# Another order of the setup's jobs, and the last four output tiles computed with their turns and products opened in free PSUM banks

**Trace summary.** How to read it: one execution, slowest core, us unless ns; L and a number is a source line. 1 busy time by engine, 2 the same in 40 slices (tenths; PEclk the granted TensorE clock), 3 DMA queues, 4 the chain that set the end, 5 groups by cost and what they waited for, 6 DMA issues and landing times.

```text
span 695.5 us, 12957 instructions; the slowest of 8 cores (692.4 to 695.5 us)
## 1 busy us (share of the span) xinstructions
PE 654.6 (94%) x4932; PEld 209.6 (30%) x4932; DVE 567.9 (82%) x1290; ACT 509.6 (73%) x628; POOL 65.5 (9%) x87
## 2 busy tenths in 40 slices
PE   2879999999999999999999999999999999999896
PEld 1335233333442332323323222222322222222233
DVE  2865788888789998999989899899999999998022
ACT  0546132126779889798898989999899888999872
POOL 2102000005610000030000300300011000000000
PEclk9999999999999999999999999999999999999999
DMA  8477730006560210301303000130000000000001
GB/s 232 142 182 144 190 102 20 2 1 129 122 132 4 40 32 2 76 2 25 53 2 67 11 1 1 21 57 1 2 1 1 1 1 1 2 1 1 2 23 39
DMA packets 17189, 32.49 MB, mean 47 GB/s; under 512 B 4264, under 2 KB 11696, under 8 KB 16360
## 3 DMA queue, kind: packets, MB, share of 16 engines
q1 hardware_dynamic: 16968, 31.28, 19.2%
q0 software_dynamic: 160, 0.39, 0.3%
HBM read 22.98 MB, written 7.37 MB: 44 GB/s over the span
## 4 chain that ended last, share of the span: by engine, by line
PE 66%; DVE 15%; ACT 5%; issue 2%; SPq 0%; DMA 0%; DVEq 0%; ACTq 0%
PE o_ps L1648 22%; PE slots L1539 15%; PE score L1614 11%; DVE att_part_max L1859 10%; PE score L814 7%; ACT prob L1764 4%; PE score L832 2%; PE slots L1702 1%; PE slots L1716 1%; DVE sim_tokens L1850 1%; PE score L806 1%; PE score L1555 1%; DVE att_unread L1856 1%; PE score L216 1%; PE o_ps L204 1%
## 5 line engine op out<-in xcount | busy, mean ns | idle before, releaser
L1764 ACT ACTIVATE prob<-score 128x1024 f32<-128x1024 f32 (+1 forms) x452 | 395.8, 932 | 53.4 <-PE score L1614 39.9
L1859 DVE TENSOR_REDUCE att_part_max<-slots 128x1 f32<-128x512 f32 x576 | 362.3, 683 | 22.9 <-PE slots L1539 19.9
L1539 PE MATMUL slots<-ops_kt,ops_qt 58*128 58x512 f16 (+1 forms) x768 | 199.0, 373 | 5.4 <-DVE att_part_max L1859 2.8
L1614 PE MATMUL score<-ops_qt,ops_kt 60*128 60x512 f16 (+3 forms) x896 | 166.4, 360 | 4.8 <-ACT prob L1764 3.0
L1648 PE MATMUL o_ps<-prob,v_f 128*17 128x512 f32 x1024 | 134.3, 598 | 0.0
L1539 PEld LDWEIGHTS slots<-ops_kt,ops_qt 58*128 58x128 f16 x768 | 55.0, 93 | 151.6 <-DVE att_part_max L1859 98.9
L1614 PEld LDWEIGHTS score<-ops_qt,ops_kt 60*128 60x128 f16 x896 | 43.2, 93 | 131.6 <-ACT prob L1764 104.1
L1648 PE MATMUL o_ps<-prob,v_a 128*17 128x512 f32 (+3 forms) x768 | 80.6, 491 | 0.1
L1856 DVE CUSTOM_DVE_ANT_0 att_unread<-slots,late 128x512 f32<-128x512 f32 (+1 forms) x128 | 66.5, 553 | 11.8 <-PE slots L1539 11.0
L814 PE MATMUL score<-sim_tokens,w_p 128*128 128x512 f32 x96 | 51.1, 632 | 1.2 <-PEq L268 1.2
L1850 DVE CUSTOM_DVE_ANT_0 sim_tokens<-slots,sim_tokens 128x512 f32<-128x512 f32 x64 | 42.0, 686 | 9.8 <-ACT sim_tokens L1749 7.8
(11 more groups left out here) (198 smaller groups left out, 500.5 us busy)
## 6 DMA issues: line engine op xcount, KB each, us to landing
sim_tokens<-in_x_t SPq DMA_DIRECT2D x16, 512.0 KB, 7.5
ops_kt<-k_parts SPq DMA_DIRECT2D x16, 256.0 KB
k_parts<-prob SPq DMA_DIRECT2D x24, 128.0 KB, 2.6
prob<-in_x_own SPq DMA_DIRECT2D x4, 512.0 KB, 11.5
ops_kt<-k_parts SPq DMA_DIRECT2D x16, 128.0 KB
ops_qt<-q_parts SPq DMA_DIRECT2D x16, 128.0 KB
q_parts<-prob SPq DMA_DIRECT2D x12, 128.0 KB, 2.4
k_parts<-ops_kt SPq DMA_DIRECT2D x8, 128.0 KB, 2.4
```

The lines of the kernel that those rows point to most:

```text
L1539: nc.tensor.matmul(slots[:, k % SLOTS, 0:w], qt[n % BUFS][rows, a, q0:q0 + P], kt[n % BUFS][rows, a, kb * QB:kb * QB + w], start=True, sto ...
L1614: mm = nc.tensor.matmul(pair[:, par, lo:QB], kt[n % BUFS][rows, a, j * P:(j + 1) * P], qt[n % BUFS][rows, a, i * QB + lo:(i + 1) * QB], st ...
L1764: nc.scalar.activation(prob[:, s % PRING, heads, lo:QB], score[:, banks, lo:QB], ACT.Exp, scale=SCALE).then_inc(exp_done, 1)
L1859: nc.vector.tensor_reduce(most, read, AX.X, ALU.max).then_inc(slot_used, 1)
```

**Old kernel.**

| | before |
|---|---|
| median of 3 runs | 697.55 us (697.03 to 716.13) |
| the profiled execution's own time | 697.52 us |
| its span, slowest of 8 cores | 695.5 us (692.4 to 695.5) |
| TensorE matmuls busy | 654.6 us (94%) |
| VectorE busy | 567.9 us (82%) |
| ScalarE busy | 509.6 us (73%) |
| GpSimd busy | 65.5 us (9%) |
| chain of work that ended last | TensorE 66%, VectorE 15%, ScalarE 5% |

**Computes.**

```python
xn = _layernorm(x, axis=-1)                  # x: (4, 2048, 256) float32
x = x + attn(xn, W_attn, alpha, beta, gamma) + ffn(xn, g_info, W_qkv, W_proj, b_proj)

# attn: 16 heads of 16 channels; values are the tokens themselves
q, k = split(xn @ W_attn.T); v = xn
att = softmax(where(tril, q @ k.T * hd ** -0.5, -inf))
y_attn = (beta * att + alpha * Id - gamma * MC) @ v    # MC: row t is the mean of tokens 0..t

# ffn: the reference's normalised tokens, split in two classes over all four batch entries
q, k, v = split(xn @ W_qkv)
sim = (qg_n * (q[:, 5:] / norm(q[:, 5:]))).sum(-1).mean(-1)   # g_info[0, 0], normalised by heads
pos = (sim - sim.min()) / (sim.max() - sim.min()) > 0.9
x_pos, x_neg = attention with keys of pos alone, of not pos alone (the 5 first tokens in both)
out = where(pos, x_pos, x_neg); the 5 first tokens: (x_pos + x_neg) / 2
y_ffn = out @ W_proj + b_proj
```

**Patch.** In `prepare`: all four parts of the own tokens are asked for ahead of the second token block; the identity comes by a DMA of its own, the other constant shapes later, and the last five token blocks in one row, before the fills that wait for ScalarE. Statistics of the first part come before the norm of the g_info row. The weights' squares go ahead of the second root on ScalarE, and their products ahead of the turns on TensorE. Of the 16 scalings of the own tokens the last four go to ScalarE. The turns of blocks 2 and 3 get PSUM banks outside the ring. The projection of block 3 stands ahead of the splits; the norms come before the dots, and the dots' weights (`w_dot`) are reduced between the splits' low parts.

In `attend`: for the last four query tiles the first 128 channels are turned in the last unit (`fin_ahead`) and their products opened in the score banks after the last exponential (`fin_open`); after the last unit four transposes in one slot (`fin_turns`), two copies, and four closing products with an addition and a store each (`fin_close`).

```diff
     means = [("mean", pp) for pp in range(OWN // 2)]
-    jobs = [("w_mean",)] + [("q", blk, m) for blk in range(3) for m in range(KC)]
-    jobs += turns(range(KBLOCKS)) + SPLITS[:FIRST] + [("q", 3, m) for m in range(KC)] + means
+    def squares_of(blk):
+        return [("q", blk, m) for m in range(KC)]
+
+
+    jobs = [("w_mean",)] + squares_of(0) + squares_of(1) + turns([0]) + squares_of(2) + turns([1, 2, 3]) + squares_of(3)
+    jobs += SPLITS[:FIRST] + means
     number = {job: n for n, job in enumerate(jobs)}
+    ringed = [job for job in jobs if job not in turns([2, 3])]
+    ring = {job: n for n, job in enumerate(ringed)}
     with ExitStack() as ctx:
...
         one_bit = sb("one_bit", [P, 7], I32)
-        bank = [score[:, r, :] for r in range(BANKS)]
+        bank = {job: score[:, n % BANKS, :] for job, n in ring.items()}
+        bank.update(zip(turns([2, 3]), (o_ps[:, :], score[:, SRING - 1, :], slots[:, 0, :], slots[:, 1, :])))
...
             sp.dma_start(raw_f[:, :, 0:C], ins["w_qkv"][:, :, 0:C]).then_inc(w_in, 16)
             tokens(0)
             own(0)
+            sp.dma_start(rows[:, :, :], ins["rows"]).then_inc(guide_rows_in, 16)
             own(1)
-            sp.dma_start(rows[:, :, :], ins["rows"]).then_inc(guide_rows_in, 16)
-            tokens(1)
             own(2)
             own(3)
-            tokens(2)
+            sp.dma_start(shape_const(const, "ident"), ins["shapes"][:, 0:P]).then_inc(ident_in, 16)
+            tokens(1)
             sp.dma_start(raw_a, ins["w_attn"]).then_inc(weights_in[0], 16)
             sp.dma_start(raw_f[:, :, C:3 * C], ins["w_qkv"][:, :, C:3 * C]).then_inc(weights_in[1], 16)
-            sp.dma_start(const["shapes"][:, :], ins["shapes"]).then_inc(shapes_in, 16)
-            tokens(3)
+            tokens(2)
+            sp.dma_start(const["shapes"][:, P:N_SHAPES], ins["shapes"][:, P:N_SHAPES]).then_inc(shapes_in, 16)
+            for blk in range(3, 8):
+                tokens(blk)
             sp.dma_start(nonreg[:, :], ins["nonreg"]).then_inc(nonreg_in, 16)
             sp.wait_ge(rows_set, 2)
             for buf in range(2):
                 for which in "kq":
                     fill_rows(sp, ops, y_f, buf, which)
-            for blk in range(4, 8):
-                tokens(blk)
             for s in range(FIRST):
                 store_parts(sp, early, s, parts)
             wait_stored(sp, spl, FIRST)
...
                 if n >= BANKS:
                     pe.wait_ge(free[n % BANKS], n // BANKS)
-                return bank[n % BANKS]
+                return bank[job]
 
             def turn(tb):
-                pe.wait_ge(xn_made, tb + 1)
+                if tb < KBLOCKS - 1:
+                    pe.wait_ge(xn_made, tb + 1)
+                else:
+                    pe.wait_ge(last_made, 4)
+                    pe.wait_ge(norm_read, 2)
                 for k in range(KC):
                     out = begin(("turn", k, tb))
                     for t in range(4):
...
-            for blk in range(3):
-                project(blk)
+            project(0)
+            project(1)
             pe.wait_ge(ones_set, 1)
             for x in range(3):
                 out = slots[:, x, :]
@@ -424,10 +440,15 @@
                     mm = nc.tensor.matmul(out[:, 0:n_c], rough_ones[:, :], squares[:, k, at:at + n_c], start=(k == 0),
                                           stop=(k == KC - 1))
                 mm.then_inc(norm_made, 1)
+            pe.wait_ge(ident_in, 16)
+            turn(0)
+            project(2)
+            turn(1)
+            turn(2)
             pe.wait_ge(shapes_in, 16)
-            turn(0)
-            turn(1)
-            pe.wait_ge(xn_made, KBLOCKS)
+            pe.wait_ge(xn_made, KBLOCKS - 1)
+            pe.wait_ge(last_made, 4)
+            pe.wait_ge(norm_read, 3)
 
             for t in range(TILES):
                 at = (OWN + 32) * (t % 2) + OWN - t // 2
@@ -435,18 +456,17 @@
                                       shape_const(const, "tiles_ahead")[:, at:at + 32], xn[:, t, :],
                                       start=(t < 4), stop=(t >= TILES - 4))
             mm.then_inc(ahead_made, 1)
-            turn(2)
             turn(3)
+            project(3)
             pe.wait_ge(turned_low, KC * KBLOCKS)
             pe.wait_ge(weights_split, 2)
             for job in SPLITS[:FIRST]:
                 out = begin(job)
                 project_tokens(nc, const, xn_t, similar, job, out).then_inc(made, 1)
-            project(3)
-            pe.wait_ge(centred, 2)
-            similarity_dots(nc, dots, similar, 0).then_inc(dots_done, 1)
             pe.wait_ge(squared, 8)
             similarity_norms(nc, norms, const, square, 0).then_inc(norms_done, 1)
+            pe.wait_ge(centred, 1 + 2 * KC)
+            similarity_dots(nc, dots, similar, 0).then_inc(dots_done, 1)
 
             pe.wait_ge(ahead_copied, 1)
             for pp in range(OWN // 2):
...
+            square_of(0, 0)
             act.wait_ge(root_asked, 1)
             nc.scalar.activation(g_inv[:, :], g_n2[:, :], ACT.Sqrt).then_inc(rooted, 1)
-            for blk in range(2):
-                for m in range(KC):
-                    square_of(blk, m)
+            square_of(0, 1)
+            square_weights(0)
+            square_weights(1)
             act.wait_ge(root_asked, 2)
             nc.scalar.activation(rstd[:, :], var[:, :], ACT.Sqrt).then_inc(rooted, 1)
-            for m in range(KC):
-                square_of(2, m)
-            square_weights(0)
-            square_weights(1)
+            square_of(1, 0)
+            act.wait_ge(centres_made, 1)
+            act.wait_ge(base_begun, KBLOCKS)
+            for t in range(TILES - 4, TILES):
+                x = t - (TILES - 4)
+                nc.scalar.activation(xn[:, t, :], xn[:, t, :], ACT.Identity, bias=minus_mean[:, x:x + 1],
+                                     scale=rstd[:, t:t + 1]).then_inc(last_made, 1)
+            square_of(1, 1)
+            copy_turned(0)
+            square_of(2, 0)
+            square_of(2, 1)
+            copy_turned(1)
+            copy_turned(2)
+            act.wait_ge(powers_made, 1)
+            high_weights(1)
+            high_weights(0)
+            copy_turned(3)
             act.wait_ge(shapes_in, 16)
             nc.scalar.copy(as_key_rows(y_f).rearrange("p (t k) -> p t k", k=P),
                            shape_const(const, "key_rows").unsqueeze(2).broadcast_to([P, TILES, P])).then_inc(rows_set, 1)
             nc.scalar.copy(as_query_rows(y_f).rearrange("p (t k) -> p t k", k=P),
                            shape_const(const, "query_rows").unsqueeze(2).broadcast_to([P, OWN, P])).then_inc(rows_set, 1)
-            copy_turned(0)
-            copy_turned(1, (0,))
-            act.wait_ge(powers_made, 1)
-            high_weights(1)
-            high_weights(0)
-            copy_turned(1, (1,))
-            copy_turned(2)
...
@@ -580,15 +605,20 @@
                     ins_ = nc.vector.bn_stats(stats[:, t, :], xn[:, t, :])
                 return ins_
 
+            statistics(0)
+            dve.wait_ge(guide_rows_in, 16)
+            chain.link(nc.vector.tensor_tensor(g_sq[:, :], qg, qg, ALU.mult))
+            nc.vector.tensor_reduce(heads_of(g_n2[:, :]), channels_of(g_sq[:, :]), AX.X, ALU.add)\
+              .then_inc(root_asked, 1)
+            statistics(1)
             dve.wait_ge(rooted, 1)
             chain.link(nc.vector.reciprocal(g_inv[:, :], g_inv[:, :]))
             refine_rsqrt(nc.vector, chain, g_inv[:, :], g_n2[:, :], g_t[:, :])
             chain.link(nc.vector.tensor_tensor(channels_of(qg), channels_of(qg),
                                                heads_of(g_inv[:, :]).unsqueeze(3).broadcast_to([P, H // 4, 4, D]),
                                                ALU.mult))
-            for fours in range(KBLOCKS):
-                ins_ = statistics(fours)
-            chain.link(ins_)
+            statistics(2)
+            chain.link(statistics(3))
             for t in range(TILES):
                 ins_ = nc.vector.bn_aggr(mv[:, t, :], stats[:, t, :])
             chain.link(ins_)
...
+
+            nc.vector.scalar_tensor_tensor(minus_mean[:, :], mv[:, TILES - 4:TILES, 0], -1.0, rstd[:, TILES - 4:TILES],
+                                           ALU.mult, ALU.mult).then_inc(centres_made, 1)
+            for t in range(TILES - 4):
                 if t % 4 == 0:
                     dve.wait_ge(base_begun, t // 4 + 1)
                 ins_ = nc.vector.tensor_scalar(xn[:, t, :], xn[:, t, :], mv[:, t, 0:1], rstd[:, t:t + 1],
@@ -606,12 +639,15 @@
 
             def low_turned(tb, ks=range(KC)):
                 for k in ks:
-                    n = number[("turn", k, tb)]
+                    job = ("turn", k, tb)
                     high, low_part = (xn_t[:, part, k, tb * QB:(tb + 1) * QB] for part in range(2))
...
             nc.vector.tensor_copy(parts_ahead[:, :], ahead_sums).then_inc(ahead_copied, 1)
 
```

(139 more changed lines are left out.)

19 lines of the change are left out of this document (12 added, 7 removed).

**Effect.** The edit saved 1.4% of the run time.

The changed kernel took 687.13 us (median of 4 runs, 685.90 to 688.97), the kernel before 697.03 and 697.55 us. The ratio is 0.9856, 95% interval 0.9818 to 0.9895: 1.4% faster, about 10 us.

A forecast was written before the change was run, and what follows sets the result against it. The prediction took VectorE's chain of small setup jobs, then TensorE's fixed-order main loop, to bound the kernel. Gains of 4 + 4.9 + 2.6 = 11.5 us gave 686.0 us, range 682.5 to 692.0.

The forecast's parts named there:

- The main cause: Setup ahead of the main loop: a chain of small jobs, shortened by 4 us up to the splits and 4.9 us behind.
- Up to the splits: Setup until TensorE's split projections: root 3 us earlier plus 1.3 us for four scalings makes 4.3 us, 4 counted.
- The root's gain: VectorE's second root in the setup: arrives at about 23.3 us, not 26.28, as own tokens and weights land sooner; 3 us.
- From the splits to the main loop: Setup behind the splits: block 3's projection (3.60 us) moves into idle time, dots' 1.34 us wait goes; 4.9 us.
- The tail: Last y_f to last addition's end: 7.5 us becomes about 3.7, but output DMAs' issuing limits the gain to perhaps 2.6 us.
- What the setup saves should reach the end: Main loop, mostly TensorE's in a fixed order: the setup's saving of 4 and 4.9 us should reach the end.
- The rival named in the forecast: Main loop, held by similarity tokens' and operands' transfers, takes up the setup's gain; with its tail half, 698 us; no separate chance.
- Its other half: Tail's extra slot delays the last unit; together with the loop taking up the setup's gain, 698 us; no separate chance.

**Why the time came out near the forecast, and which step failed.**

The forecast was 11.5 us of gain and 686.0 us, with a range of 682.5 to 692.0; measured were 10 us and 687.13. That it came so near is in part luck: by the means of the eight cores, what was gained ahead of the main loop and in the tail was 0.9 us more than forecast, and 2.0 us that the forecast had at nothing were lost in the main loop.

**The main cause, held.** The setup ahead of the main loop was a chain of small jobs with idle time on TensorE, and it got shorter: the main loop's first product came at 60.1 us instead of 69.5 in the mean of the cores, 60.15 instead of 71.48 on the slowest. That is 9.4 of the 10.5 us by which the mean span fell. With the projection of similarity block 3 alone put back behind the six split projections, 5.4 us of it went; with the old order of loads alone, 2.4.

**Up to the splits: said 4 us, measured 3.8 in the mean and 4.9 on the slowest core.** The reciprocal of the second root (that of the own tokens' normalisation) was put at 23.3 us and came at 23.14. The four scalings moved to ScalarE were priced at 1.3 us; with all sixteen on VectorE the splits started 1.30 us later after that reciprocal. The root's gain was expected from own tokens and weights that land sooner. With the old order of loads the own tokens' statistics were ready earlier (20.8 against 22.0 us), and the root was later all the same, behind squares of weights that landed later: the weights' part held, the own tokens' did not.

**From the splits to the main loop: said 4.9 us, measured 5.6 and 6.4. This size was off.** The forecast added 3.60 us for block 3's projection and 1.34 for the wait of the dots (the similarity's products with the g_info row), and took the 9.54 us of the splits as fixed. They were not: on four of eight cores before, the slowest among them, they ran partly at half clock and took 9.35 to 9.54 us; they take 7.94 now on all eight. All eight had waited 1.80 us just before them, so what set those four apart is open. That an idle gap there costs clock is shown by two runs: with 4.7 us of idle time ahead of them the splits took 10.39 us in the mean, and with eight products of no use put in that gap 7.94 on every core.

**The tail: said 2.6 us, measured 3.0, but only 1.7 of it is the new code.** With the old tail put back behind the new setup it took 8.8 us, not the 10.2 it took before, since the clock stayed full there; the new one takes 7.1. Why the clock no longer falls in the tail with either code is open. The forecast also took 4.14 us as the time to issue the last four output DMAs. That is the time from the first issue to the last, with the waits for the additions in it; one took 0.33 us to issue, and in the changed kernel all four went out in 1.80 us. What holds the end there is their landing: 2.6 to 2.9 us from issue, 1.8 to 2.5 before.

**"What the setup saves should reach the end": this step failed.** The forecast charged the main loop nothing for an earlier start. It took 1.96 us more in the mean and 3.6 on the slowest core. Of the mean, 1.14 is TensorE's wait for its first operands. Their load is chained behind the splits' stores, and those behind DMAs that fill constant rows, in one queue. On the slowest core the load went out 14.9 us ahead of its first use before, with no wait, and 9.9 ahead now, with 2.2 us of wait. With four of the fills moved behind the load the wait fell to 0.06 us and the loop to 614.71 us; that kernel took 686.03 us, too near to 687.13 to call the time resolved, since the kernel before was 0.8 us faster too when timed beside it.

The other 0.8 us is the clock. Two cores that waited over 2 us dropped to the half clock right after; three others dropped between 150 and 170 us, around four products that took 3.42 us instead of 1.89, and one of these three again at 190 us. Each dip costs 1.2 to 1.6 us once the wait is taken off. The two lines are from a core of the changed kernel with such a dip (core 4) and one without (core 3):

```profile
157.89 3.42 PE L858 MATMUL score<-sim_term,shapes 128*16 128x512 f32 x4
157.68 1.89 PE L858 MATMUL score<-sim_term,shapes 128*16 128x512 f32 x4
```

That the early dips go with the waits is seen by core: in all kernels looked at, the five cores that waited 2.1 us or more for their operands dipped then, and none that waited up to 1.7 us. One core dipped there without that wait, behind 1.95 us of idle time ahead of the main loop. The later dips are not explained: one core of the kernel before had one too, the kernel with four fills moved has them on four cores, and the kernel with block 3's projection put back has none.

**The rival named in the forecast** was that the main loop, held by the operands' and the similarity tokens' transfers, takes up the setup's gain. It pointed at the operands rightly, but the loop gave back 2 us, not nine. Its other half, that the extra slot of the tail delays the last unit, did not occur: with the old tail put back the loop took 613.6 us on undisturbed cores, as with the new one (613.7).

**What to carry to other kernels.**

When a stage is shortened, look up what had slack because the stage was long: here a load chained behind stores and fills in one DMA queue, asked for 14.9 us ahead of its use before and 9.9 after, which was 2.2 us too late. Time that TensorE idles is paid twice if its clock falls: here, independent work moved into the 4.7 us gap brought 3.5 us for its length and 2.75 for the slow start behind the gap. So an equal stretch that is longer on some cores (9.54 against 7.94 us) is a sign to look at the granted clock. Split the result by marks that all cores have; the slowest core's difference alone mixes code, waits and clock. And do not price an issue by a merged line: the 4.14 us of the four output DMAs held 1.3 us of issuing.

**What the runs showed of the hardware.**

Products that nobody needs made a kernel faster: 3.6 us of them in a 4.7 us gap brought the main loop 1.93 us forward and the time from 689.3 to 688.46 us, since 36 products behind them took 7.94 us instead of 9.5 to 10.9.

In the changed setup some of VectorE's operations with two inputs are slow beside GpSimd's additions to `base`, on the same core. Timeline of VectorE and GpSimd, slowest core:

```profile
11.85 2.68 POOL L568 TENSOR_TENSOR base<-prob,cls_rows 128x512 f32<-128x512 f32 x2 [9.82 <-DMA cls_rows<-in_rows]
11.96 1.43 DVE L610 TENSOR_TENSOR cls_g_sq<-cls_rows 128x256 f32<-128x256 f32 x1
...
13.96 1.40 DVE L605 BATCH_NORM_STATS2 cls_stats<-prob 128x6 f32<-128x256 f32 x4
...
15.05 2.51 POOL L568 TENSOR_TENSOR base<-prob,cls_rows 128x512 f32<-128x512 f32 x2 [0.52 <-DMA prob<-in_x_own]
...
16.38 1.22 DVE L175 TENSOR_TENSOR cls_g_t<-cls_g_t,cls_g_n 128x16 f32<-128x16 f32 x1
```

The first product of 128x256 took 0.43 us on the slowest core of the kernel before, where it started 0.06 us ahead of GpSimd's, and 1.43 here, 0.11 us behind it; the one of 128x16 took 0.17 and 1.22, ending as GpSimd's does (17.6 us). It is a matter of when they meet: on core 0 of the kernel before the 128x16 one took 1.19 us, and on the seven other cores of the changed one 0.17. The statistics, with one input, did not slow. The Trainium skill, "SBUF — State Buffer", SBUF: two separate sides, says that a VectorE operation with two SBUF inputs and a GpSimd operation that reads SBUF share a port pair, and that the first to start holds it for its whole instruction. By that rule, the trace agrees. The root gains little from these 2 us: the weights' squares ahead of it on ScalarE end at 22.6 us on this core, and it starts at 22.89.
